# Four of the seven first-layer products of a field-crossing network in three float32r passes

## The chip, the cores and the metric

The program runs on one core of one Trainium2 chip. A NeuronCore has five engines that run their own instruction lists and meet only at semaphores: TensorE (PE in the profile; its weight loads are PEld), VectorE (DVE), ScalarE (ACT), GpSimd (POOL) and SyncE (SP), which here only starts transfers. The metric is the device time of one execution in microseconds. Three executions of the kernel before took 1312.2, 1314.68 and 1315.1 us; the median, 1314.68, is the time before.

## The reference

For 1024 examples, 39 embedding rows of 16 numbers each are gathered from 39 tables. Three layers of a compressed interaction network follow, then a small tower. With `e` of shape (1024, 39, 16):

```python
for W in [f0, f1, f2]:                      # f0: (39*39, 128), f1 and f2: (128*39, 128)
    z = einsum('bfd,bgd->bfgd', x0, xk).reshape(b, f * g, d)
    cur = einsum('bpd,pm->bmd', z, W)       # 128 maps
    outs.append(cur)
    xk = cur
result = sum(concatenate(outs, axis=1), axis=-1)        # (1024, 384)
h = relu(concat([result, dense_ctx]) @ W_top1 + b_top1) # 400 -> 512
h = relu(h @ W_top2 + b_top2)                           # 512 -> 256
y = h @ W_top3                                          # 256 -> 1
```

Everything is float32.

## The kernel before, in words

The batch is cut into 8 tiles of 128 examples, and each tile into 4 chunks of 32. A chunk has 32 x 16 = 512 columns (example and embedding element), one PSUM bank wide. There are 32 chunks, `g` = 0 to 31; `c` = g % 4 is the chunk's place in its tile.

**First layer.** The products of pairs of fields are symmetric, so the kernel keeps the pairs (f, f + delta) for delta 0 to 20: 21 deltas in 7 groups of 3, 3 x 39 = 117 rows each. For each group `i` SP's queue loads the shifted rows into `pairs[:, i, :]` (117 x 512), DVE multiplies them in place by the unshifted rows `same` (L724), and PE multiplies by the 117 x 128 weights `ws[:, i, :]` and accumulates the seven in the bank `ps_l1` (`front` of TensorE, L409 to L414). This is a plain float32 matmul; the profile shows it as two instructions. Then ACT rounds the bank to float32r (`x1h`, L596), and DVE makes the residue `x1l` (L730) and the sums over the 16 elements (L735).

**Second layer.** It works in 20 slots per chunk, `u` = 0 to 19: two halves of ten field groups (four fields each; the tenth has three). In each slot PE fills two banks of a ring of six (`ps_ring`); each bank takes three float32r passes, high x high, high x low, low x high (L436 to L438). The field's values then scale the parts of the bank. In eight of the 20 slots (groups 0, 2, 5 and 7 of each half) ACT does it (L612), and POOL folds the results (L379, and at the end of a half L383, L387 and L395). In the other twelve DVE does it and accumulates (L755, L758), eight instructions for the two banks, which alternate between them, so both banks come free at the end of the eight. PE may enter a bank only when what was put in it six turns before has been read (`emptied`, L416 to L420).

**Third layer and tower.** In `gram_of` PE takes one float32 matmul for 8 examples (L446), four per chunk, which also use banks of the ring. The third layer's 39 matmuls of a tile (L457) and the tower (L473, L482, L492) are spread over the next tile's slots: they stand in the second part of its first chunk (c = 0, from u = 15), in c = 1, and a little in c = 2. The chunks c = 2 and c = 3 and the first 15 slots of c = 0 hold almost nothing but the two first layers.

**Order.** Each engine's list is written out by hand, slot after slot. In chunk g PE's product `i` of the first layer of chunk g + 1 stands after the second-layer passes of slot 2i, at u = 0, 2, ..., 12 (`L1_AT`). DVE makes the pairs of chunk g + 2 at u = 6, 8, ..., 18 (`MULT_AT`), behind its own products of that slot, and the residue and sums of chunk g + 1 at u = 15. Chunks 0 and 1 have a start-up order of their own (`FIRST_MULT_AT`, `FIRST_L1_AT`), because their pairs must be made in the same span. SP's reload of `pairs[:, i, :]` waits for the count of `s_l1` that product i raises (L319).

Of the kernel before, what the change touches and what calls it, by code (L numbers as in the profile page):

```python
# [5 lines left out]
F32 = mybir.dt.float32  # L6
F32R = mybir.dt.float32r
I32 = mybir.dt.int32
U32 = mybir.dt.uint32
ALU = mybir.AluOpType  # L10
# [3 lines left out]
P = 128  # L14
# [6 lines left out]
ALL = TILES * CHUNKS  # L21
N = CHUNK_B * DIM
DELTAS = 3
ROWS = DELTAS * FIELDS
PAIRS = 7
# [14 lines left out]
SLOTS = HALVES * GROUPS  # L40
TSLOTS = CHUNKS * SLOTS
ON_ACT = (0, 2, 5, 7)
NA = len(ON_ACT)
RING = 6
LATER = 2
FC = FIELDS + 1
HID1, HID2, CTX = 512, 256, 16
# [40 lines left out]
def mults_at(g, u):  # L88

    early = [(n + 1, at.index(SLOTS * g + u)) for n, at in enumerate(FIRST_MULT_AT)  # L90
             if SLOTS * g + u in at]
    n = g + 2
    if len(FIRST_MULT_AT) < n < ALL and u in MULT_AT:
        early.append((n, MULT_AT.index(u)))
    return early


def column(f):
# [4 lines left out]
def place(j):  # L103

    return j // GROUPS, j % GROUPS
# [29 lines left out]
def build(nc, t_ids, t_first, t_table, t_ctx, t_wu, t_wl, t_w1, t_w2, t_top1, t_b1, t_top2, t_b2, t_top3,  # L135
          t_ident, t_mask, x0_dram, xt_dram, t_out):
    with ExitStack() as ctx:
        def sb(name, shape, dt=F32):
            return ctx.enter_context(nc.sbuf_tensor(name, shape, dt))
# [4 lines left out]
        def sem(name):  # L144
            return ctx.enter_context(nc.semaphore(name))
# [3 lines left out]
        ws = sb("ws", [ROWS, PAIRS, P])  # L149
# [11 lines left out]
        first = sb("first", [P, GATHERS], I32)  # L161
# [3 lines left out]

        same = sb("same", [ROWS, 2, N])
        pairs = sb("pairs", [ROWS, PAIRS, N])
        x0t = sb("x0t", [P, 3, 4, UNITS, GATHERS])
        x1h = sb("x1h", [P, 2, N], F32R)
        x1l = sb("x1l", [P, 2, N], F32R)  # L170
# [17 lines left out]

        ps_ring = [bank(f"ps_ring{i}") for i in range(RING)]
        ps_l1 = bank("ps_l1")  # L190
# [19 lines left out]
        s_ws = sem("s_ws")  # L210
# [2 lines left out]
        s_ones = sem("s_ones")  # L213
        s_zeros = sem("s_zeros")
        s_z1 = sem("s_z1")
        s_l1 = sem("s_l1")
        s_x1h = sem("s_x1h")
        s_x1l = sem("s_x1l")
# [32 lines left out]
        def gathered(n):  # L251

            return s_emb[n % AHEAD], LAND * GATHERS * (n // AHEAD + 1)

        def later_at(q, a):
            return ((NA - 1) * q + a - 1) % LATER

# [18 lines left out]
        def ring(*what):  # L276
            return ps_ring[turn_of[what] % RING]

# [129 lines left out]
        def _(pe):  # L408
            def front(n, i):  # L409
                if i == 0:  # L410
                    wait(pe, s_sums, n)
                pe.wait_ge(s_z1, PAIRS * n + i + 1)
                nc.tensor.matmul(ps_l1[:, :], ws[:, i, :], pairs[:, i, :],  # L413
                                 start=(i == 0), stop=(i == PAIRS - 1)).then_inc(s_l1, 1)  # L414

            def emptied(*what):  # L416

                e = turn_of[what] - RING
                if e >= 0:
# [146 lines left out]
        def _(act):  # L566
# [13 lines left out]
            def spread_rows(n):  # L580

                wait(act, s_xt_dram, LAND * n)
                if n >= 2:
# [6 lines left out]
                              spread[:, :, :].rearrange("p i k -> p (i k)")  # L590
                              ).then_inc(s_xt_dram, LAND)

            def take_high(n):
                act.wait_ge(s_l1, PAIRS * (n + 1))
                wait(act, s_y, 2 * SLOTS * (n - 1))
                nc.scalar.copy(x1h[:, n % 2, :], ps_l1[:, :]).then_inc(s_x1h, 1)  # L596

            def products(j):
                q, k = place(j)
                g, h = q // 2, q % 2  # L600
                if k == ON_ACT[0]:
                    wait(act, s_x2t, q - 1)
                    act.wait_ge(*x0t_there(g))
                a = ON_ACT.index(k)
                if a > 0 and (NA - 1) * q + a - 1 >= LATER:
                    act.wait_ge(s_fold, folded((NA - 1) * q + a - 1 - LATER))
                to = later[:, later_at(q, a), :, :] if a else prod[:, q % 2, :, :]
                for i in range(2):
                    act.wait_ge(s_y, 2 * j + i + 1)
                    for f in fields_of(k):  # L610
                        n = f - GF * k
                        ins = nc.scalar.mul(to[:, i, P * n:P * n + P],  # L612
                                            ring("y", j, i)[:, P * n:P * n + P],
                                            x0t[:, g % 3, f % 4, 2 * h + i, f // 4:f // 4 + 1])
                    ins.then_inc(s_prod, 1)
# [71 lines left out]
            for g in range(ALL):  # L687
                t, c = g // CHUNKS, g % CHUNKS
                for u in range(SLOTS):
                    ut = SLOTS * c + u  # L690
                    j = SLOTS * g + u
                    if place(j)[1] in ON_ACT:
                        products(j)
                    if g == 0 and u == SECOND_STORE_AT:
                        store(2)
                    if u == SPREAD_AT and g + 2 < ALL:
                        spread_rows(g + 2)
                    if u == STORE_AT and g + 3 < ALL:
                        store(g + 3)
                    if g + 1 < ALL and u == (HIGH_AT if g else FIRST_HIGH_AT):  # L700
                        take_high(g + 1)
                    if g > 0 and u - 1 in gram_at(c):
                        take_gram(g - 1, gram_at(c).index(u - 1))
                    if u in DIAG_AT:
                        spread_fields(g, DIAG_AT.index(u))
                    if t > 0:
                        tail(t, ut)
                    if ut == CTX_AT:
                        act.wait_ge(s_zeros, 1)
                        wait(act, s_h1_ps, t)  # L710
                        act.dma_start(ctxt[0:CTX, :], t_ctx[t]).then_inc(s_ctx, LAND)
# [7 lines left out]
        def _(dve):  # L719
# [7 lines left out]
            def take_low(n):  # L727
                t, c = n // CHUNKS, n % CHUNKS
                dve.wait_ge(s_x1h, n + 1)
                nc.vector.tensor_tensor(x1l[:, n % 2, :], ps_l1[:, :],  # L730
                                        x1h[:, n % 2, :].bitcast(F32), ALU.subtract
                                        ).then_inc(s_x1l, 1)
                if c == 0:
                    wait(dve, s_sum1, t)
                nc.vector.tensor_reduce(sum1_next[:, CHUNK_B * c:CHUNK_B * c + CHUNK_B],  # L735
                                        ps_l1[:, :].rearrange("p (b i) -> p b i", i=DIM),
                                        AX_X, ALU.add).then_inc(s_sums, 1)

            def products(j):
                q, k = place(j)  # L740
# [47 lines left out]
            for g in range(ALL):  # L788
                t, c = g // CHUNKS, g % CHUNKS
                for u in range(SLOTS):  # L790
                    j = SLOTS * g + u
                    if place(j)[1] not in ON_ACT:
                        products(j)
                    for n, i in mults_at(g, u):
                        front(n, i)
                    if g + 1 < ALL and u == (LOW_AT if g else FIRST_LOW_AT):
                        take_low(g + 1)
                    if SLOTS * c + u == SUM1_AT:
                        move_sums(t)
# [55 lines left out]
```

## Time and profile before

| | |
|---|---|
| median of three executions | 1314.68 us |
| profiled execution, its own time | 1315.27 us |
| its span, first to last instruction | 1313.5 us |
| mean granted clock of TensorE | 0.995 of full speed |
| PE busy | 97% of the span, 5616 matmul instructions |
| PEld busy | 74% |
| DVE busy | 79%, 3248 instructions |
| ACT busy | 57%, 2572 instructions |
| POOL busy | 75%, 708 instructions |
| chain that ended last | PE 84%, DVE 10%, issue 3% |

Busy is the share of the span in which an engine ran something. Matmuls overlap each other, so the length of one says little and the distance from start to start says what it costs. The chain is followed back from the last instruction: each piece of it is either what released the next or what stood before it on the same engine.

### The profile page before, as it was taken

What the parts mean: (1) busy time and instruction counts of PE and PEld (TensorE: products, weight loads), DVE (VectorE), ACT (ScalarE), POOL (GpSimd) and SP (SyncE); (2) the same over time, 40 slices, a digit from 0 to 9 for tenths busy, and PEclk for the clock granted to TensorE, in tenths of its full rate; (3) what the DMA queues carried; (4) which work ended last, traced back from release to release, by engine and by line L of the source; (5) the groups of instructions that cost most, each with busy time, mean ns of one, the idle gap of its engine ahead of it and who ended that gap; (6) DMA issues with size and microseconds to landing.
All of it is one profiled execution on the core that took longest, in us unless ns stands there. A gap on an engine that the chain in (4) does not pass through costs nothing.

```text
span 1313.5 us, 19924 instructions
## 1 busy us (share of the span) xinstructions
PE 1270.3 (97%) x5616; PEld 973.4 (74%) x5616; DVE 1039.5 (79%) x3248; ACT 752.9 (57%) x2572; POOL 988.3 (75%) x708
## 2 busy tenths in 40 slices
PE   2898999999999999999999999999999999999998
PEld 2566777877777777777778877787777877777777
DVE  3798988678886888778887788868898678886783
ACT  1455666466654666556665566655666466654672
POOL 6889888768886788858886788867888768853563
PEclk9898999999999999999999999999999999999999
DMA  5543332123222432223222242222222134222000
GB/s 178 117 99 82 94 96 64 53 50 70 62 56 57 45 73 61 63 48 64 60 63 56 48 70 64 64 45 56 63 63 63 53 51 68 62 54 55 2 1 1
DMA packets 182084, 81.91 MB, mean 62 GB/s; under 512 B 139740, under 2 KB 151005, under 8 KB 181975
## 3 DMA queue, kind: packets, MB, share of 16 engines
q1 hardware_dynamic: 103518, 70.80, 21.4%
q10 hardware_dynamic: 68216, 7.29, 3.9%
q0 software_dynamic: 10240, 2.58, 2.8%
q8 instruction: 44, 0.72, 0.2%
q14 instruction: 66, 0.53, 0.1%
HBM read 74.12 MB, written 6.49 MB: 61 GB/s over the span
## 4 chain that ended last, share of the span: by engine, by line
PE 84%; DVE 10%; issue 3%; DMA 1%; POOL 1%; ACT 0%; SPq 0%; ACTq 0%; POOLq 0%; DVEq 0%
PE ps_ring L437 57%; PE ps_l L413 14%; DVE acc L758 8%; PE ps_mlp L457 5%; PE ps_ring L446 4%; PE ps_mlp L473 2%; PE ps_mlp L482 1%; DVE x1l L730 1%; POOL emb L359 1%; DVE sum_next L735 1%; DVE pairs L724 1%; PE ps_mlp L522 1%; DMA pairs<-x_dram 1%; DMA x_dram<-emb 0%; DMA emb<-in_table,rows_of 0%
## 5 line engine op out<-in xcount | busy, mean ns | idle before, releaser
L758 DVE SCALAR_TENSOR_TENSOR acc<-ps_ring,x0t,acc 128x128 f32<-128x128 f32 x2816 | 769.5, 343 | 184.2 <-PE ps_ring L437 184.1
L379 POOL TENSOR_TENSOR prod<-prod,later 128x1024 f32<-128x1024 f32 x192 | 460.1, 2396 | 226.2 <-ACT later L612 224.3
L437 PE MATMUL ps_ring<-wh,x1h 128*128 128x512 f32 (+1 forms) x1280 | 599.5, 468 | 13.4 <-DVE acc L758 10.7
L612 ACT ACTIVATE later<-ps_ring,x0t 128x128 f32<-128x128 f32 x1536 | 417.0, 383 | 333.4 <-PE ps_ring L437 321.7
L437 PE MATMUL ps_ring<-wl,x1h 128*128 128x512 f32 (+1 forms) x1280 | 500.1, 391 | 0.0
L437 PE MATMUL ps_ring<-wh,x1l 128*128 128x512 f32 (+1 forms) x1280 | 499.3, 390 | 0.0
L359 POOL DMA_INDIRECT emb<-in_table,rows_of x320 | 328.5, 1027 | 66.9 <-issue 39.0
L437 PEld LDWEIGHTS ps_ring<-wh,x1h 128*128 128x128 f32 x1280 | 242.3, 189 | 104.7 <-issue 36.0
L437 PEld LDWEIGHTS ps_ring<-wl,x1h 128*128 128x128 f32 x1280 | 242.7, 190 | 77.5 <-issue 34.7
L437 PEld LDWEIGHTS ps_ring<-wh,x1l 128*128 128x128 f32 x1280 | 241.5, 189 | 52.1
L413 PE MATMUL ps_l<-pairs,ws 117*128 117x512 f32 x448 | 229.6, 595 | 0.7 <-DVE pairs L724 0.7
L724 DVE TENSOR_TENSOR pairs<-pairs,same 117x512 f32<-117x512 f32 x224 | 213.6, 956 | 14.3 <-DMA pairs<-x_dram 14.3
L612 ACT ACTIVATE prod<-ps_ring,x0t 128x128 f32<-128x128 f32 x512 | 139.1, 382 | 147.7 <-PE ps_ring L437 147.7
L622 ACT ACTIVATE diag<-x0t,mask 128x160 f32<-128x160 f32 x256 | 116.7, 628 | 3.1 <-ACT y L668 3.1
L383 POOL TENSOR_TENSOR prod<-prod 128x512 f32<-128x512 f32 x64 | 100.3, 1568 | 5.0
L413 PEld LDWEIGHTS ps_l<-pairs,ws 117*128 117x128 f32 x448 | 85.0, 190 | 23.2 <-DVE pairs L724 2.8
L446 PE MATMUL ps_ring<-diag,x2t 128*128 128x320 f32 x256 | 89.5, 432 | 1.2 <-POOL x2t L395 1.2
L457 PEld LDWEIGHTS ps_mlp<-gram,w 128*128 128x128 f32 x546 | 74.9, 191 | 18.8 <-issue 13.5
L755 DVE TENSOR_SCALAR acc<-ps_ring,x0t 128x128 f32<-128x128 f32 x128 | 44.3, 348 | 41.9 <-PE ps_ring L437 39.7
L457 PE MATMUL ps_mlp<-gram,w 128*128 128x128 f32 x546 | 75.6, 274 | 0.0
L634 ACT COPY gram<-ps_ring 128x320 f32<-128x320 f32 x128 | 58.8, 460 | 17.6 <-PE ps_ring L446 14.5
L446 PEld LDWEIGHTS ps_ring<-diag,x2t 128*128 128x128 f32 x256 | 48.0, 189 | 27.4 <-issue 18.1
(46 smaller groups left out, 362.3 us busy)
## 6 DMA issues: line engine op xcount, KB each, us to landing
pairs<-x_dram SPq DMA_DIRECT2D x221, 234.0 KB
same<-x_dram SPq DMA_DIRECT2D x32, 234.0 KB
emb<-in_table,rows_of POOLq DMA_INDIRECT x320
xt_dram<-spread ACTq DMA_DIRECT2D x32, 80.0 KB
x0t<-xt_dram SPq DMA_DIRECT2D x32, 80.0 KB, 3.1
gram<-in_w SPq DMA_DIRECT2D x3, 832.0 KB, 7.9
w<-in_w SPq DMA_DIRECT2D x13, 192.0 KB, 3.2
x_dram<-emb ACTq DMA_DIRECT2D x32, 72.0 KB, 2.6
```

The source lines that it names most:

```text
L359: pool.indirect_dma_start(emb[0:m, n % AHEAD, k, :], None, t_table, bass.IndirectOffsetOnAxis(ap=rows_of[0:m, n, k:k + 1].bitcast(U32), ax ...
L379: nc.gpsimd.tensor_tensor(part, part, later[:, later_at(q, a), :, :], ALU.add).then_inc(s_fold, 1)
L383: nc.gpsimd.tensor_tensor(part[:, :, 0:2 * P], part[:, :, 0:2 * P], part[:, :, 2 * P:4 * P], ALU.add).then_inc(s_fold, 1)
L413: nc.tensor.matmul(ps_l1[:, :], ws[:, i, :], pairs[:, i, :], start=(i == 0), stop=(i == PAIRS - 1)).then_inc(s_l1, 1)
L437: mm = nc.tensor.matmul(out, x[:, g % 2, P * s:P * s + P], w[:, cols], start=(m == 0), stop=(m == 2))
L446: nc.tensor.matmul(ring("gram", g, s)[:, 0:FC * UB], x2t[:, g % 2, s, :], diag[:, g % 2, s, :, :].rearrange("p f b -> p (f b)"), start=Tru ...
L457: mm = nc.tensor.matmul(ps_mlp[:, 0:P], w2[:, f, :], gram[:, column(f), :], start=(f == 0), stop=(f == FIELDS - 1))
L612: ins = nc.scalar.mul(to[:, i, P * n:P * n + P], ring("y", j, i)[:, P * n:P * n + P], x0t[:, g % 3, f % 4, 2 * h + i, f // 4:f // 4 + 1])
L622: ins = nc.scalar.mul(diag[:, g % 2, :, :, b].rearrange("p s (j k) -> p j s k", j=4), x0t[:, g % 3, :, :, :], mask[:, b:b + 1])
L634: nc.scalar.copy(gram[:, :, at:at + UB], ring("gram", g, s)[:, 0:FC * UB].rearrange("p (f b) -> p f b", b=UB)).then_inc(s_gram, 1)
L724: nc.vector.tensor_tensor(pairs[:, i, :], pairs[:, i, :], same[:, n % 2, :], ALU.mult).then_inc(s_z1, 1)
L758: nc.vector.scalar_tensor_tensor(to, src, x0, to, ALU.mult, ALU.add).then_inc(s_acc, 1)
```

## The change

Of the seven first-layer products of chunks 2 to 31, numbers 1, 3, 5 and 6 are no longer one float32 matmul but three float32r passes, as in the second layer. ACT rounds the pairs to `zh`, DVE subtracts to get the residue `zl`, with three buffers for each. The weights are split in the same way, once, in chunk 0. The other three products, and all seven of chunks 0 and 1, stay as they were.

```diff
+SPLIT = (1, 3, 5, 6)
+SPLIT_FROM = 2
+SPLIT_HIGH_AT = (17, 1, 5, 7)
+SPLIT_LOW_AT = (20, 4, 8, 10)
+SPLIT_W_AT = 12
+Z_BUFS = 3
+def splits_at(g, u, at):
+    made = []
+    for v, slot in enumerate(at):
+        n = g + 1 if v else g + (2 if slot < SLOTS else 1)
+        if slot % SLOTS == u and SPLIT_FROM <= n < ALL:
+            made.append((n, v))
+    return made
...
             def front(n, i):
                 if i == 0:
                     wait(pe, s_sums, n)
-                pe.wait_ge(s_z1, PAIRS * n + i + 1)
-                nc.tensor.matmul(ps_l1[:, :], ws[:, i, :], pairs[:, i, :],
-                                 start=(i == 0), stop=(i == PAIRS - 1)).then_inc(s_l1, 1)
+                first, last = i == 0, i == PAIRS - 1
+                if n >= SPLIT_FROM and i in SPLIT:
+                    v = SPLIT.index(i)
+                    if n == SPLIT_FROM and v == 0:
+                        pe.wait_ge(s_wsl, 1)
+                    pe.wait_ge(s_zl, split_turn(n, v) + 1)
+                    b = split_buf(n, v)
+                    for m, (w, z) in enumerate(((wsh, zh), (wsl, zh), (wsh, zl))):
+                        mm = nc.tensor.matmul(ps_l1[:, :], w[:, v, :], z[:, b, :],
+                                              start=(first and m == 0), stop=(last and m == 2))
+                    mm.then_inc(s_l1, 1)
+                else:
+                    pe.wait_ge(s_z1, PAIRS * n + i + 1)
+                    nc.tensor.matmul(ps_l1[:, :], ws[:, i, :], pairs[:, i, :],
+                                     start=first, stop=last).then_inc(s_l1, 1)
...
+            def take_z_high(n, v):
+                act.wait_ge(s_z1, PAIRS * n + SPLIT[v] + 1)
+                e = split_turn(n, v) - Z_BUFS
+                if e >= 0:
+                    act.wait_ge(s_l1, PAIRS * (SPLIT_FROM + e // len(SPLIT))
+                                + SPLIT[e % len(SPLIT)] + 1)
+                nc.scalar.copy(zh[:, split_buf(n, v), :], pairs[:, SPLIT[v], :]
+                               ).then_inc(s_zh, 1)
...
                     if place(j)[1] in ON_ACT:
                         products(j)
+                    for n, v in splits_at(g, u, SPLIT_HIGH_AT):
+                        take_z_high(n, v)
+                    if g == 0 and u == SPLIT_W_AT:
+                        split_w()
...
+            def take_z_low(n, v):
+                dve.wait_ge(s_zh, split_turn(n, v) + 1)
+                b = split_buf(n, v)
+                nc.vector.tensor_tensor(zl[:, b, :], pairs[:, SPLIT[v], :],
+                                        zh[:, b, :].bitcast(F32), ALU.subtract
+                                        ).then_inc(s_zl, 1)
...
                     if place(j)[1] not in ON_ACT:
                         products(j)
+                    if g == 0 and u == SPLIT_W_AT + 1:
+                        split_w()
+                    for n, v in splits_at(g, u, SPLIT_LOW_AT):
+                        take_z_low(n, v)
                     for n, i in mults_at(g, u):
                         front(n, i)
```

`take_z_high` and the first call site are ACT's, `take_z_low` and the second are DVE's. `split_w` is four copies of 117 x 128 on ACT (`wsh`) and four subtractions of the same size on DVE (`wsl`). The slots come out so for chunk g + 1: ACT rounds products 1, 3, 5 and 6 at u = 17 of the chunk before, and at u = 1, 5 and 7; DVE subtracts at u = 0, 4, 8 and 10; PE uses them at u = 2, 6, 10 and 12. At u = 8 and u = 10 the subtraction stands between DVE's products (at 8) and a multiplication of pairs (at both).

## Rows read from the trace of the kernel before

**Rows 1.** The page, busy time (share of span) and instructions of an engine.

```profile
PE 1270.3 (97%) x5616; PEld 973.4 (74%) x5616; DVE 1039.5 (79%) x3248; ACT 752.9 (57%) x2572; POOL 988.3 (75%) x708
```

**Rows 2.** Windows: stretch, length, busy PE, PEld, DVE, ACT, POOL, clock, DMA share, GB/s.

```profile
79.00:117.50 38.50, 34.16 (x133) 23.81 (x131) 38.50 (x103) 22.77 (x78) 35.58 (x25) 0.99 0.40 103
...
315.50:351.50 36.00, 35.72 (x143) 26.49 (x143) 31.91 (x104) 22.76 (x78) 30.87 (x23) 1.00 0.29 64
351.50:390.30 38.80, 38.80 (x174) 29.76 (x172) 32.94 (x107) 23.05 (x79) 32.08 (x24) 1.00 0.28 60
390.30:436.50 46.20, 46.20 (x242) 37.35 (x240) 32.21 (x102) 23.98 (x83) 30.40 (x22) 1.00 0.23 51
```

**Rows 3.** Waits, 140 to 1257 us: who for whom, us, times, longest.

```profile
PEld ps_ring L437 <- DVE acc L758: 13.4, 28, 0.7
```

**Rows 4.** Timeline of PE: start, length, what, [idle before, releaser].

```profile
320.55 1.02 PE L413 MATMUL ps_l<-pairs,ws 117*128 117x512 f32 x2
...
327.86 1.02 PE L413 MATMUL ps_l<-pairs,ws 117*128 117x512 f32 x2
...
335.37 1.02 PE L413 MATMUL ps_l<-pairs,ws 117*128 117x512 f32 x2
...
337.46 0.40 PE L437 MATMUL ps_ring<-wh,x1h 128*128 128x512 f32 x1
...
349.64 0.50 PE L437 MATMUL ps_ring<-wh,x1h 128*128 128x512 f32 x1 [0.28 <-DVE acc L758]
...
401.80 1.02 PE L413 MATMUL ps_l<-pairs,ws 117*128 117x512 f32 x2
402.66 0.83 PE L457 MATMUL ps_mlp<-gram,w 128*128 128x128 f32 x6
```

**Rows 5.** The chain that ended last: start, length, merged pieces.

```profile
321.57 2.79 PE ps_ring L437 x12
```

**Rows 6.** One line's instructions: duration ns min/median/max, first and last start.

```profile
L724 DVE TENSOR_TENSOR pairs<-pairs,same x224: 674/693/3306, 29.2 to 1223.2; 117x512 f32<-117x512 f32 x112
...
L730 DVE TENSOR_TENSOR x1l<-ps_l,x1h x32: 679/685/692, 37.5 to 1254.9; 128x512 fp32r<-128x512 f32 x32
...
L596 ACT CAST x1h<-ps_l x32: 585/587/637, 36.9 to 1250.1; 128x512 fp32r<-128x512 f32 x32
```

**Rows 7.** The page, costliest groups: busy, mean ns, idle before.

```profile
L724 DVE TENSOR_TENSOR pairs<-pairs,same 117x512 f32<-117x512 f32 x224 | 213.6, 956 | 14.3 <-DMA pairs<-x_dram 14.3
```

**Rows 8.** Timeline of DVE in the chunk that starts at 315.5.

```profile
318.93 0.77 DVE L755 TENSOR_SCALAR acc<-ps_ring,x0t 128x128 f32<-128x128 f32 x2
...
323.00 3.97 DVE L758 SCALAR_TENSOR_TENSOR acc<-ps_ring,x0t,acc 128x128 f32<-128x128 f32 x15 [0.35 <-PE ps_ring L437]
...
331.56 0.35 DVE L758 SCALAR_TENSOR_TENSOR acc<-ps_ring,x0t,acc 128x128 f32<-128x128 f32 x1 [0.35 <-PE ps_ring L437]
332.25 1.90 DVE L758 SCALAR_TENSOR_TENSOR acc<-ps_ring,x0t,acc 128x128 f32<-128x128 f32 x7 [0.34 <-PE ps_ring L437]
334.07 0.94 DVE L724 TENSOR_TENSOR pairs<-pairs,same 117x512 f32<-117x512 f32 x1
334.93 1.63 DVE L758 SCALAR_TENSOR_TENSOR acc<-ps_ring,x0t,acc 128x128 f32<-128x128 f32 x6
336.48 1.02 DVE L724 TENSOR_TENSOR pairs<-pairs,same 117x512 f32<-117x512 f32 x1
...
341.31 0.35 DVE L758 SCALAR_TENSOR_TENSOR acc<-ps_ring,x0t,acc 128x128 f32<-128x128 f32 x1 [0.45 <-PE ps_ring L437]
```

**Rows 9.** Timeline of POOL, the folds.

```profile
332.05 2.40 POOL L379 TENSOR_TENSOR prod<-prod,later 128x1024 f32<-128x1024 f32 x1
334.52 1.63 POOL L383 TENSOR_TENSOR prod<-prod 128x512 f32<-128x512 f32 x1
...
414.00 1.29 POOL L383 TENSOR_TENSOR prod<-prod 128x512 f32<-128x512 f32 x1
```

More of the change, by code:

```diff
@@ L167, in build @@
         pairs = sb("pairs", [ROWS, PAIRS, N])
+        zh = sb("zh", [ROWS, Z_BUFS, N], F32R)
+        zl = sb("zl", [ROWS, Z_BUFS, N], F32R)
+        wsh = sb("wsh", [ROWS, len(SPLIT), P], F32R)
+        wsl = sb("wsl", [ROWS, len(SPLIT), P], F32R)
         x0t = sb("x0t", [P, 3, 4, UNITS, GATHERS])
@@ L215, in build @@
         s_z1 = sem("s_z1")
+        s_zh = sem("s_zh")
+        s_zl = sem("s_zl")
+        s_wsh = sem("s_wsh")
+        s_wsl = sem("s_wsl")
         s_l1 = sem("s_l1")
@@ L253, in gathered, with split_turn, split_buf @@
             return s_emb[n % AHEAD], LAND * GATHERS * (n // AHEAD + 1)
+        def split_turn(n, v):
+            return len(SPLIT) * (n - SPLIT_FROM) + v
+        def split_buf(n, v):
+            return split_turn(n, v) % Z_BUFS
         def later_at(q, a):
@@ L591, in spread_rows, with split_w @@
                               ).then_inc(s_xt_dram, LAND)
+            def split_w():
+                act.wait_ge(s_ws, 1)
+                for v, i in enumerate(SPLIT):
+                    ins = nc.scalar.copy(wsh[:, v, :], ws[:, i, :])
+                ins.then_inc(s_wsh, 1)
+            def take_z_high(n, v):
[6 more added lines that the diff above has]
+                               ).then_inc(s_zh, 1)
             def take_high(n):
@@ L737, in take_low, with split_w @@
                                         AX_X, ALU.add).then_inc(s_sums, 1)
+            def split_w():
+                dve.wait_ge(s_wsh, 1)
+                for v, i in enumerate(SPLIT):
+                    ins = nc.vector.tensor_tensor(wsl[:, v, :], ws[:, i, :],
+                                                  wsh[:, v, :].bitcast(F32), ALU.subtract)
+                ins.then_inc(s_wsl, 1)
+            def take_z_low(n, v):
[4 more added lines that the diff above has]
+                                        ).then_inc(s_zl, 1)
             def products(j):
```

## The prediction, made before the changed kernel ran

> **What bounds the kernel now.** Begin with the page: PE is busy 97% of the span, the next engine, DVE, 79% [rows 1]. A busy PE need not be a full one, so the next view is the timeline. A float32 product that starts at 401.80 is followed by the next work at 402.66, and the passes of the second layer follow each other without a gap, twelve in 2.79 us [rows 4, 5]. So PE is the bound almost everywhere, and what is taken from its list should come off the time, unless another engine is close behind. The windows by chunk say where one is. In the chunk from 315.5 to 351.5, one with little of the third layer in it, DVE is busy 31.9 of 36.0 us; in the two next, which carry the third layer, 32.9 of 38.8 and 32.2 of 46.2; in the start, 79 to 117.5, it is busy all of 38.5 while PE works 34.2 [rows 2]. The waits confirm it: between 140 and 1257 us PE's loads wait for DVE 28 times, 13.4 us in all, never over 0.7 [rows 3]. Half of the chunks therefore have a DVE that is already late once per chunk: there PE starts at 349.64 after an idle time that ends with DVE's last product [rows 4]. The recorded idle time, 0.28, is short because matmul records overlap; counted in starts, the pass before began 0.23 + 0.44 earlier, so the stall is 0.44.
>
> **The gain on PE.** A float32 product costs 402.66 - 401.80 = 0.86 us [rows 4]. A float32r pass costs 2.79 / 12 = 0.2325, three 0.70 [rows 5]. I take that for 117 rows too. Four products in each of 30 chunks: 120 x 0.1625 = 19.5 us, or 0.65 per chunk. That is the ceiling. From here on the sum is what is given back.
>
> **ACT.** Four copies of 512 columns per chunk. The nearest row, the same rounding out of PSUM, is 0.59 [rows 6]; 2.4 us in an engine busy 22.8 of 36 [rows 2]. They stand behind ACT's products of their slot and ahead of idle time, so nothing for the path; the last of the bounds is that a copy delays a bank's release by 0.59 once a chunk (at u = 17, where a copy of the third layer's bank is queued behind it). I take 0.
>
> **DVE.** The subtraction has two inputs in SBUF and 117 x 512 elements, as the multiplication of pairs has: least 0.67, median 0.69, mean 0.956 [rows 6, 7]. A like subtraction with one input in PSUM is 0.69 and never more [rows 6]. Successors start 0.08 before the end (334.93 against 334.07 + 0.94 [rows 8]), so a residue occupies 0.60 to 0.88: 2.4 to 3.5 us per chunk, on top of 31.9 in a chunk that would like to be 35.35 long. It fits by 0 to 1 us, so where it stands decides.
>
> The difference between 0.69 and 0.956 is GpSimd. The multiplication of 334.07 ends at 335.01, 0.56 after POOL's fold that began at 332.05 ended; and the next fold, begun at 334.52, lasts 1.63 where another of its kind needs 1.29 [rows 8, 9]. Each waits for the other's whole instruction. The Trainium skill says just this (SBUF — State Buffer, Who interferes with whom): a VectorE instruction with two SBUF inputs contends with a GpSimd instruction that reads SBUF, and the one that starts first holds the shared ports to its end. By that rule all 120 residues are exposed, and all 120 of ACT's copies are not; the trace agrees for the multiplications. It does not say who goes first when a DVE instruction follows another while POOL waits.
>
> Now lay the four residues into the chunk from 315.5.
> - u = 0: DVE is free of slot 19 at 318.93; one wait of 0.5 and the work end by 320.0, and PE wants product 1 at 320.55 [rows 4, 8]. Nothing. Slot 1 starts 1.0 later and has that much slack before slot 3.
> - u = 4: DVE ends the slot at 323.00 + 3.97 = 326.97, less 0.16; the residue ends 327.5, product 3 is wanted at 327.86 - 0.16 = 327.70 [rows 4, 8]. A margin of 0.2, and 0 is taken.
> - u = 8: slot 8 ran from 331.56 to 334.07; two products shorter it ends at 333.75. The fold, 332.05 to 334.45 before, moves by less, to about 334.3 (it follows ACT and a gather), so the residue ends at 334.86. PE wants product 5 at 335.37 - 0.32 = 335.05. Then multiplication (0.60) and slot 9 (1.55) end at 336.93, and the bank is free some 0.15 before. PE wants it at 337.46 - 0.49 = 336.97. No stall, by 0.2 [rows 4, 8, 9].
> - u = 10: residue behind one more fold as the multiplication of 336.48 is today (1.02, thus 0.4 of wait), to 337.9; multiplication to 338.5, slot 11 (2.25) to 340.7, multiplication of u = 12 to 341.3. Slot 13 would have begun at 341.31 - 0.65 = 340.66. But there DVE waits between its first and second bank; that wait takes up 0.54. It is 0.1 late, so the stall of 0.44 at the chunk's end becomes 0.54 [rows 4, 8].
>
> Such a chunk therefore keeps 0.55 of its 0.65. There are 15 of them (c = 2 and c = 3, chunks 2 to 30). The seven c = 0 have the same first half and slack behind: they lose 0.05. In the seven c = 1 the residue of u = 8 meets the fold of 414.00, which takes 1.29 [rows 9], so 0.2 to 0.3 is lost; 0.25 taken. Given back: 15 x 0.1 + 7 x 0.05 + 7 x 0.25 = 3.6.
>
> **The start.** Chunk 1 is bound by DVE [rows 2], so its 0.65 is not gained and its four residues cost in full, 2.4 to 3.5 (the mean of 0.956 again; waits there are longer, up to the maximum of 3.3 for one [rows 6]); 3.5 taken. The weights' split, four subtractions of 128 columns, is a quarter of a residue each with a fixed part: 0.6 to 1.2 in all, 0.9 taken. Together 5.05.
>
> **Sum.** 19.5 - 3.6 - 5.05 = 10.85. From the profiled execution's own 1315.3 (span 1313.5 and 1.8 around it) 1304.4; the median is 0.6 below it, so I predict 1304 us. Its own range, with the margins of 0.2 either way in each chunk, is 1299 to 1311.
>
> **Rivals.**
> *POOL gets in between (slower).* The place is u = 8, between residue and multiplication. POOL's half fold is waiting then. If it takes the ports when the residue releases them, the multiplication waits 1.29 [rows 9]; slot 9 ends that later, the margin of 0.2 becomes a stall of 0.9 at the first bank of slot 9, 1.15 in c = 0, 0.85 in c = 1. Net per chunk +0.25, +0.5, +0.2: 3.8 + 3.5 + 1.4, and 4.4 for the start: +13, 1328. It decides from the point where it costs over 0.65 per chunk. For it: POOL's fold follows 0.07 behind the one before, it is always waiting then. Against: at 334.45 it was the other one, DVE, that got in between two folds [rows 8, 9]. The skill's rule named above gives no order, which is why this stands at nearly even terms.
> *DVE becomes the bound of all 15 light chunks.* If lateness moves its multiplications under the 2.40 folds, they go as chunk 1 does, 38.5 us against 36: +37, about 1350. For it: chunk 1 itself. Against: by the layout above DVE catches up at slot 13.
> *Full gain.* The residues fall between folds and only the start costs its least: 1315 - 19.5 + 1.5 = 1297. Against: mean 0.956 for today's seven.
> *PE waits for the residues.* The margins of 0.2 at u = 4 and u = 8 fail by 0.3 to 0.5 each: the 10.85 is used up, 1314 to 1318. It is also where the case ends that a float32r pass of this shape is dearer than 0.2325 (at 0.28 no gain is left).
>
> **How the numbers follow.** Forecast 0.47, POOL in between 0.28, DVE bound 0.07, full gain 0.08, PE waits 0.10. Range 1297 to 1331: it takes in the POOL case and the full gain, and leaves out the DVE-bound one and the edges. Faster or slower by 0.2% (2.6 us) is what can be told from no change. Faster: forecast less its upper edge, and full gain, 0.54. Same: half of PE waits, the forecast's edge, 0.12. Slower: 0.34.
>
> **What would show it.** PE busy falls by 15 to 20 us in any case. Right: the second-layer passes after slot 11 start as soon as those before them end, light chunks are 35.4 to 35.6 long, DVE waits for PE at slot 13. Wrong: a stall on DVE of about 1 us in the second bank of slot 11; multiplications at u = 8 of 1.9 instead of 0.7; residues' mean over 1.2; idle time of the first-layer passes ended by `zl`; light chunks over 36.0.

## The result: slower by 1.3%

The changed kernel takes 1331.4 us (median of four executions, 1329.8 to 1333.9) against 1314.3 before: a ratio of 1.0129 with a 95% interval of 1.0117 to 1.0142. I had said 1304, in a range that ended at 1331. The direction was wrong, the time lies 0.4 us outside, and it is 3.4 us from the time of the rival in which POOL gets in between (1328).

### The profile page after: what moved, and what is told of

It reads as the page before. It is cut to its first block, busy times and chain, and to the rows that moved or that the text cites. A ratio compares the mean times of both kernels' runs of the same rounds, so it can differ in the third digit from the quotient of the medians.

```text
span 1329.1 us, 20530 instructions
## 1 busy us (share of the span) xinstructions
PE 1266.1 (95%) x5736; PEld 988.3 (74%) x5736; DVE 1140.4 (86%) x3372; ACT 816.9 (61%) x2696; POOL 1038.2 (78%) x708
## 4 chain that ended last, share of the span: by engine, by line
PE 69%; DVE 20%; issue 5%; ACT 2%; DMA 1%; POOL 1%; ACTq 1%; SPq 0%; POOLq 0%; DVEq 0%
PE ps_ring L479 49%; DVE acc L833 14%; PE ps_l L450 5%; PE ps_mlp L499 5%; PE ps_l L455 5%; DVE pairs L785 4%; PE ps_ring L488 3%; PE ps_mlp L515 2%; ACT later L669 1%; PE ps_mlp L524 1%; POOL emb L389 1%; DVE x1l L791 1%; PE ps_mlp L564 1%; DVE sum_next L796 1%; DMA pairs<-x_dram 1%
## 5 line engine op out<-in xcount | busy, mean ns | idle before, releaser
L833 DVE SCALAR_TENSOR_TENSOR acc<-ps_ring,x0t,acc 128x128 f32<-128x128 f32 x2816 | 768.9, 341 | 126.2 <-PE ps_ring L479 124.7
L409 POOL TENSOR_TENSOR prod<-prod,later 128x1024 f32<-128x1024 f32 x192 | 461.8, 2405 | 184.9 <-ACT later L669 182.7
L479 PE MATMUL ps_ring<-wh,x1h 128*128 128x512 f32 (+1 forms) x1280 | 575.9, 450 | 26.8 <-DVE acc L833 21.9
L479 PE MATMUL ps_ring<-wl,x1h 128*128 128x512 f32 (+1 forms) x1280 | 499.5, 390 | 0.0
L479 PE MATMUL ps_ring<-wh,x1l 128*128 128x512 f32 (+1 forms) x1280 | 498.1, 389 | 0.0
L389 POOL DMA_INDIRECT emb<-in_table,rows_of x320 | 344.3, 1076 | 66.8 <-issue 38.2
L479 PEld LDWEIGHTS ps_ring<-wh,x1h 128*128 128x128 f32 x1280 | 241.4, 189 | 120.3 <-DVE acc L833 38.5
L479 PEld LDWEIGHTS ps_ring<-wl,x1h 128*128 128x128 f32 x1280 | 241.9, 189 | 62.5 <-issue 18.1
L479 PEld LDWEIGHTS ps_ring<-wh,x1l 128*128 128x128 f32 x1280 | 240.9, 188 | 52.7
L785 DVE TENSOR_TENSOR pairs<-pairs,same 117x512 f32<-117x512 f32 x224 | 217.8, 974 | 13.8 <-DMA pairs<-x_dram 13.8
L810 DVE TENSOR_TENSOR zl<-pairs,zh 117x512 fp32r<-117x512 f32 x120 | 113.0, 941 | 0.0
L455 PE MATMUL ps_l<-pairs,ws 117*128 117x512 f32 x208 | 106.7, 597 | 0.8 <-DVE pairs L785 0.8
L413 POOL TENSOR_TENSOR prod<-prod 128x512 f32<-128x512 f32 x64 | 100.6, 1572 | 5.0
L425 POOL TENSOR_TENSOR x2t<-prod,acc 128x256 f32<-128x256 f32 x64 | 74.6, 1166 | 9.9 <-issue 8.5
L647 ACT CAST zh<-pairs 117x512 fp32r<-117x512 f32 x120 | 80.3, 669 | 1.5 <-DVE pairs L785 1.5
```

The lines of the kernel that those rows point to most:

```text
L389: pool.indirect_dma_start(emb[0:m, n % AHEAD, k, :], None, t_table, bass.IndirectOffsetOnAxis(ap=rows_of[0:m, n, k:k + 1].bitcast(U32), ax ...
L409: nc.gpsimd.tensor_tensor(part, part, later[:, later_at(q, a), :, :], ALU.add).then_inc(s_fold, 1)
L413: nc.gpsimd.tensor_tensor(part[:, :, 0:2 * P], part[:, :, 0:2 * P], part[:, :, 2 * P:4 * P], ALU.add).then_inc(s_fold, 1)
L455: nc.tensor.matmul(ps_l1[:, :], ws[:, i, :], pairs[:, i, :], start=first, stop=last).then_inc(s_l1, 1)
L479: mm = nc.tensor.matmul(out, x[:, g % 2, P * s:P * s + P], w[:, cols], start=(m == 0), stop=(m == 2))
L785: nc.vector.tensor_tensor(pairs[:, i, :], pairs[:, i, :], same[:, n % 2, :], ALU.mult).then_inc(s_z1, 1)
```

## The profile after

The page of the changed kernel, busy time and instructions, the chain by engine, and four of the costliest groups. In this kernel L479 is the second layer's passes, L833 and L830 are DVE's products, L785 is the multiplication of pairs, L810 the residue, L647 ACT's rounding, L409 POOL's long fold (1024 columns), L413 and L417 its two short ones (512 and 256 columns; I call the first the half fold), and L425 its addition that ends a half:

```profile
PE 1266.1 (95%) x5736; PEld 988.3 (74%) x5736; DVE 1140.4 (86%) x3372; ACT 816.9 (61%) x2696; POOL 1038.2 (78%) x708
...
PE 69%; DVE 20%; issue 5%; ACT 2%; DMA 1%; POOL 1%; ACTq 1%; SPq 0%; POOLq 0%; DVEq 0%
...
L785 DVE TENSOR_TENSOR pairs<-pairs,same 117x512 f32<-117x512 f32 x224 | 217.8, 974 | 13.8 <-DMA pairs<-x_dram 13.8
L810 DVE TENSOR_TENSOR zl<-pairs,zh 117x512 fp32r<-117x512 f32 x120 | 113.0, 941 | 0.0
L425 POOL TENSOR_TENSOR x2t<-prod,acc 128x256 f32<-128x256 f32 x64 | 74.6, 1166 | 9.9 <-issue 8.5
L647 ACT CAST zh<-pairs 117x512 fp32r<-117x512 f32 x120 | 80.3, 669 | 1.5 <-DVE pairs L785 1.5
```

DVE has 101 us more of work than in [rows 1], near the top of the bounds (72 to 106), and its share of the chain has doubled from 10% to 20%. The residue's mean, 0.941, is close to that of the multiplication in [rows 7], 0.956. PE is busy 4 us less than before, not the 15 to 20 I named as certain. A busy PE counts overlapping records, and these change with stalls: in experiment six, which has the same passes and no stall at slot 11, PE is busy 16.6 us less than before.

The windows of one tile's chunks (c = 3, 0, 1), and of the start, as in [rows 2]:

```profile
79.00:117.50 38.50, 35.38 (x137) 24.69 (x137) 38.50 (x103) 22.83 (x76) 35.56 (x26) 1.00 0.38 96
317.70:354.30 36.60, 35.55 (x148) 26.95 (x147) 35.13 (x107) 24.91 (x82) 32.57 (x23) 1.00 0.27 63
354.40:393.40 39.00, 38.59 (x177) 30.44 (x176) 36.01 (x110) 25.14 (x83) 33.65 (x24) 1.00 0.26 60
393.40:440.90 47.50, 46.32 (x244) 37.84 (x243) 36.42 (x106) 26.23 (x87) 32.40 (x22) 1.00 0.22 49
```

The c = 3 chunk is 0.6 longer than before by these windows, and DVE is busy 35.1 us of it. For a finer measure I compared the start of every bank's second pass in the two traces, because the second pass has no idle time of its own ahead of it; by that measure the chunk is 0.70 longer. PE in the same chunk:

```profile
338.77 0.40 PE L479 MATMUL ps_ring<-wl,x1h 128*128 128x512 f32 x1
339.01 0.39 PE L479 MATMUL ps_ring<-wh,x1l 128*128 128x512 f32 x1
340.18 0.50 PE L479 MATMUL ps_ring<-wh,x1h 128*128 128x512 f32 x1 [0.78 <-DVE acc L833]
340.52 0.39 PE L479 MATMUL ps_ring<-wl,x1h 128*128 128x512 f32 x1
...
353.30 0.34 PE L479 MATMUL ps_ring<-wl,x1h 128*128 128x384 f32 x1
353.48 0.34 PE L479 MATMUL ps_ring<-wh,x1l 128*128 128x384 f32 x1
353.81 0.44 PE L479 MATMUL ps_ring<-wh,x1h 128*128 128x384 f32 x1
354.09 0.34 PE L479 MATMUL ps_ring<-wl,x1h 128*128 128x384 f32 x1
```

The banks of slot 11 should be 0.70 apart; they are 1.75 (338.77 to 340.52). That is the bank of [rows 4] at 337.46, with a stall of 1.05. The banks of slot 19 are 0.79 apart instead of 0.53, which is 0.26 more. On the other side, each product in three passes saves PE 0.15. So the chunk gains 1.05 + 0.26 - 4 x 0.15 = 0.71 us.

DVE and POOL at slots 8 to 10 of that chunk:

```profile
336.00 1.14 DVE L810 TENSOR_TENSOR zl<-pairs,zh 117x512 fp32r<-117x512 f32 x1
337.06 1.77 DVE L785 TENSOR_TENSOR pairs<-pairs,same 117x512 f32<-117x512 f32 x1
338.76 1.63 DVE L833 SCALAR_TENSOR_TENSOR acc<-ps_ring,x0t,acc 128x128 f32<-128x128 f32 x6
340.31 0.67 DVE L810 TENSOR_TENSOR zl<-pairs,zh 117x512 fp32r<-117x512 f32 x1
340.91 0.68 DVE L785 TENSOR_TENSOR pairs<-pairs,same 117x512 f32<-117x512 f32 x1
```

```profile
334.17 2.41 POOL L409 TENSOR_TENSOR prod<-prod,later 128x1024 f32<-128x1024 f32 x1
336.65 1.63 POOL L413 TENSOR_TENSOR prod<-prod 128x512 f32<-128x512 f32 x1
...
340.55 1.77 POOL L425 TENSOR_TENSOR x2t<-prod,acc 128x256 f32<-128x256 f32 x1
```

The residue begins at 336.00, waits for the fold that ends at 336.58, and ends 0.56 after it, as laid out. The multiplication begins at 337.06 and should end at 337.7; it ends at 338.83, 0.55 after the half fold (336.65 + 1.63 = 338.28). POOL got in between. DVE's products of slot 9 come 1.1 us late, and PE stops at slot 11, where it needs the bank that they free.

ACT, in front of the last bank of slot 19:

```profile
350.74 2.18 ACT L669 ACTIVATE later<-ps_ring,x0t 128x128 f32<-128x128 f32 x8 [1.17 <-PE ps_ring L479]
352.76 0.67 ACT L647 CAST zh<-pairs 117x512 fp32r<-117x512 f32 x1
353.27 0.48 ACT L691 COPY gram<-ps_ring 128x320 f32<-128x320 f32 x1
```

The copy that frees the third layer's bank begins 0.51 later than it would behind the products alone, and PE starts at 353.81, when it has ended.

**The whole sum.** Read in the same way for every chunk:

- the start (chunks 0 and 1): -0.1;
- 14 chunks with c = 2 or 3, called light chunks below: +0.68 to +0.79 each (the first, chunk 2, +0.44), together 10.0;
- seven chunks with c = 0: +0.19 each (0.61 lost at slot 12 and 0.18 at slot 14), 1.3;
- seven chunks with c = 1: +0.26 each (0.35 lost where PE waits for the residue of product 5 itself, 0.49 at slot 11), 1.8;
- three chunks (9, 14 and 21) in which the last bank of slot 19 came 0.9 to 1.2 later still: 3.1;
- chunk 30: -0.5.

Together +15.6, which is the spans' difference (1329.1 - 1313.5). Chunk 30 is an experiment that the kernel makes by itself: it has residues, but no pairs of a later chunk to multiply, and nothing is lost at slot 11. It does not decide alone, because DVE also has seven multiplications less there.

## Experiments

Two theories were put against each other. Theory 1: an instruction's cost depends on what stands beside it at the ports that DVE and POOL share; at slot 8 POOL's half fold gets in. Theory 2: DVE's added volume costs wherever it stands. Beside each run the kernel before ran on the same chip, with medians of 1314.6 to 1315.2; the ratios below are to it.

**One: the residue apart from its neighbour**

```diff
-SPLIT_LOW_AT = (20, 4, 8, 10)
+SPLIT_LOW_AT = (20, 4, 7, 10)
```

> The residue of product 5 moves from slot 8, where it stands right before a multiplication of pairs, to slot 7, where DVE has no products of its own. Theory 1 (POOL's fold gets in between residue and multiplication at slot 8, and PE then waits 1.05 us at the second bank of slot 11 in the chunks c = 2 and 3, 0.6 in c = 0, 0.5 in c = 1): these stalls go, 13 x 1.05 + 7 x 0.6 + 7 x 0.5 = 21 us, and the time is 1310 us, below before. The multiplication at slot 8 has a mean near 1.0 instead of 1.8. Theory 2 (the volume of 120 residues on DVE costs, wherever they stand): DVE's work is the same, so 1328 to 1334.

1332.9 us, ratio 1.0133 (1.0112 to 1.0153). By its time theory 2 had won. By its trace it had not: in the chunks c = 0, 1 and 2 the stalls of slots 11 and 12 were gone, and they were 0.44, 0.60 and 0.34 shorter than before the change. (The multiplication of slot 8 now waits alone; its mean there is 1.29, against 1.64 in the changed kernel and the 1.0 expected.) But six c = 3 chunks were 3.6 to 3.7 longer, and the first 2.5. DVE, then POOL, then PE in one of them:

```profile
338.70 1.17 DVE L840 COPY sum<-sum_next 128x128 f32<-128x128 f32 x1
339.79 0.59 DVE L830 TENSOR_SCALAR acc<-ps_ring,x0t 128x128 f32<-128x128 f32 x2
340.31 1.63 DVE L833 SCALAR_TENSOR_TENSOR acc<-ps_ring,x0t,acc 128x128 f32<-128x128 f32 x6
341.86 3.26 DVE L785 TENSOR_TENSOR pairs<-pairs,same 117x512 f32<-117x512 f32 x1
...
339.02 0.75 POOL L425 TENSOR_TENSOR x2t<-prod,acc 128x256 f32<-128x256 f32 x1
342.17 2.39 POOL L409 TENSOR_TENSOR prod<-prod,later 128x1024 f32<-128x1024 f32 x1
...
346.99 0.73 PE L479 MATMUL ps_ring<-wh,x1h 128*128 128x512 f32 x1 [2.21 <-DVE acc L833]
347.51 0.63 PE L479 MATMUL ps_ring<-wl,x1h 128*128 128x512 f32 x1
347.94 0.63 PE L479 MATMUL ps_ring<-wh,x1l 128*128 128x512 f32 x1
```

The copy of the sums (`move_sums`, once per tile, at slot 10 of c = 3) takes 1.17 instead of the 0.21 it takes in the kernels before and after: it waits for POOL's addition, though it has a single input. Because of this delay of 1 us the multiplication of slot 12 starts only at 341.86, and it waits for the whole of a fold that is recorded from 342.17 on. One collision is gone and another has come.

The 3.6 has a second part, TensorE's clock. After the stall the passes stand 0.43 apart instead of 0.23, and the window (columns as in [rows 2]) shows the lower of the two granted levels, 1.2 instead of 2.4 GHz:

```profile
347.10:350.50 3.40, 3.40 (x8) 2.66 (x9) 3.40 (x12) 1.14 (x4) 0.67 (x1) 0.50 0.26 28
```

The six chunks at 3.6 to 3.7 each have such a stretch of 3.4 us behind their stall; the one at 2.5 has a stall of the same kind and no such stretch. So the collision costs 2.5 per tile, and the clock 1.1 to 1.2 more in six of seven, some 7 us of the run. All four executions have a mean granted clock of 0.987 to 0.990, where the kernel before has 0.995 to 1.0.

**Two: the mirror image.** The multiplication moves instead, the residue stays at 8.

```diff
-MULT_AT = (6, 8, 10, 12, 14, 16, 18)
+MULT_AT = (6, 7, 10, 12, 14, 16, 18)
```

> The residue stays at slot 8 and its neighbour moves instead: the multiplication of pairs 1 of the chunk after next goes from slot 8 to slot 7. Theory 1 (it is the pair of two-input instructions back to back while a fold waits): the stall at slot 11 goes here too, 1309 to 1314 us. Theory 2 (volume): 1328 to 1334. A third reading, that the residue at slot 8 alone makes DVE late because it waits for the rest of the 2.4 us fold: half of the gain only, about 1320.

1331.8 us, ratio 1.0134 (1.0112 to 1.0156). The same picture: the stalls of slots 11 and 12 are gone (in c = 1 the wait for product 5 stays), and each c = 3 chunk is 2.5 to 3.7 longer, all of it from slot 15 on: 2.5 to 2.6 in the three without a stretch of lower clock, 3.6 to 3.7 in the four with one. Both ways of parting the two end their stall, and both open the other. The residue still waits for the long fold at slot 8 here, so that wait alone does not make the stall of slot 11.

**Three: PE's gain by itself**

```diff
-                    pe.wait_ge(s_zl, split_turn(n, v) + 1)
+                    pe.wait_ge(s_zh, split_turn(n, v) + 1)
...
-                    for m, (w, z) in enumerate(((wsh, zh), (wsl, zh), (wsh, zl))):
+                    for m, (w, z) in enumerate(((wsh, zh), (wsl, zh), (wsh, zh))):
...
-                    for n, v in splits_at(g, u, SPLIT_LOW_AT):
-                        take_z_low(n, v)
```

> The four products stay in three float32r passes and ACT still rounds, but DVE makes no residues of the pairs: the third pass reads the rounded pairs again, so the output lacks the low part of the pairs. It prices PE's gain with ACT's copies, without DVE's part. Both theories: 30 chunks x 0.60 = 18 us (the passes of the changed kernel start 0.70 apart from the next work, not 0.86) less 13 x 0.26 for the copy of the third layer's bank that ACT's rounding delays at slot 17: 1299 to 1301 us. If it is above 1306, something other than the residues costs, and both theories are short.

1303.8 us, ratio 0.9911 (0.9895 to 0.9928). 3 us above what was expected: two late banks of slot 19 (2.3 us) stay in it, and each c = 0 chunk keeps 0.44 of 0.60 because of the 0.18 lost at slot 14. That loss is there without any residue; its cause was not looked for. PE's gain is there, and the 120 residues as placed cost 1331.4 - 1303.8 = 28 us.

**Four: the added work without PE's gain**

```diff
-                    for m, (w, z) in enumerate(((wsh, zh), (wsl, zh), (wsh, zl))):
-                        mm = nc.tensor.matmul(ps_l1[:, :], w[:, v, :], z[:, b, :],
-                                              start=(first and m == 0), stop=(last and m == 2))
+                    mm = nc.tensor.matmul(ps_l1[:, :], ws[:, i, :], pairs[:, i, :],
+                                          start=first, stop=last)
```

> The four products are single float32 matmuls again, as before the change, but ACT's roundings and DVE's residues are still made and PE still waits for them; their results are not used. It prices the added DVE and ACT work without PE's gain. Theory 1: PE wants the bank of slot 11 0.45 later than in the changed kernel, so the stalls there are 0.6 in 13 chunks, 0.15 in seven, 0 in seven; with slot 19's 0.26 x 13 and what is left of the late copies this is +12 to +15 us, 1326 to 1330. Theory 2 (DVE's volume sets the time of the light chunks whatever PE does): 1331, as the changed kernel.

1338.3 us, ratio 1.0178 (1.0156 to 1.0199): a miss of both theories, by 8 and 7 us. I had let PE want the bank of slot 11 0.45 later with DVE's lateness unchanged. But two of the three products ahead of that bank stand before slot 8, so DVE gets the work of slot 8 later too. Only the third gives slack, 0.15, and the residue waits 0.2 less for the long fold (0.94 long in the c = 3 chunk looked at, against 1.14). The stalls that result are 0.7 to 0.8 at slot 11 (c = 2, 3), 0.45 at slot 12 (c = 0) and 0.7 in two parts (c = 1). PE's gain of 18 us is worth only 6 to 7 when the stall stands behind it.

**Five: both collisions removed**

```diff
-SUM1_AT = 70
+SUM1_AT = 62
...
-SPLIT_LOW_AT = (20, 4, 8, 10)
+SPLIT_LOW_AT = (20, 4, 7, 10)
```

> Residue of product 5 at slot 7, and DVE's copy of the 16-element sums (move_sums) moved from slot 10 to slot 2 of the chunk c = 3. With the residue at 7 alone the stall of slot 11 was gone but every c = 3 chunk lost 3.6 us: the copy waited 1 us for POOL, and the multiplication of slot 12 then started 0.3 us before the record of a 2.4 us fold and waited for all of it (3.26 us). Theory 1 (collisions at the shared ports, set by where each instruction stands): that chunk now goes like c = 2, 0.33 shorter than before; per tile -0.33 - 0.33 - 0.43 - 0.60 = -1.7, seven tiles -11.8, three late copies of the bank at slot 19 +3: 1304 to 1307 us. Theory 2 (DVE's volume; a stall removed comes back elsewhere): 1325 to 1333.

1304.2 us, ratio 0.9922 (0.9905 to 0.9938). Every c = 3 chunk now is 0.32 to 0.38 shorter than before, and the clock does not fall there. DVE's list is that of the changed kernel but for the place of two instructions, and 27 us went with these two. Theory 2 falls.

**Six: and slot 19's stall.** As five, with

```diff
-SPLIT_HIGH_AT = (17, 1, 5, 7)
+SPLIT_HIGH_AT = (18, 1, 5, 7)
```

> As r7_copy_early, and ACT's rounding of product 1 goes from slot 17 to slot 18, behind the copy of the third layer's bank instead of ahead of it. Theory 1: the 0.26 us at the last bank of slot 19 goes in 13 chunks and the late ones of 1 us too: 6 us less, 1299 to 1302. If slot 19's stall has another cause: as r7_copy_early. Theory 2: 1325 to 1333.

1299.4 us, ratio 0.9885 (0.9868 to 0.9901), as expected. Light chunks are 0.60 shorter than before, which is all of the gain (c = 0 keeps 0.44). From chunk 2 on this trace is 5.4 us shorter than that of experiment five. The window of one of them, and its instructions at slots 6 to 8:

```profile
314.40:349.80 35.40, 35.13 (x148) 27.27 (x147) 34.40 (x108) 24.91 (x82) 31.17 (x23) 1.00 0.28 67
...
328.66 1.34 DVE L785 TENSOR_TENSOR pairs<-pairs,same 117x512 f32<-117x512 f32 x1
329.92 0.68 DVE L810 TENSOR_TENSOR zl<-pairs,zh 117x512 fp32r<-117x512 f32 x1
330.52 2.26 DVE L833 SCALAR_TENSOR_TENSOR acc<-ps_ring,x0t,acc 128x128 f32<-128x128 f32 x8
332.70 1.10 DVE L785 TENSOR_TENSOR pairs<-pairs,same 117x512 f32<-117x512 f32 x1
```

DVE is busy 34.4 of 35.4 us and late nowhere. The residue at 329.92 stands behind a multiplication that had waited, but POOL has a gather there and no fold to get in with.

**Seven and eight: controls.** Only the copy of the sums moved, in the changed kernel and in the one before.

> The changed kernel with only the copy of the sums moved from slot 10 to slot 2 of c = 3; the residue stays at 8. Theory 1: the copy of slot 10 did not collide there (0.21 us), the stall of 1.05 us at slot 11 stays: 1329 to 1333. Theory 2: no change, 1331. If it falls by over 5 us, the copy was the cause all along.

> The kernel before with the copy of the sums moved alike. It tells whether the copy's place is worth anything without the change: 1313 to 1316 by both theories, since DVE waits for PE at slots 11 and 13 there.

1329.5 (1.0111, 1.0094 to 1.0128) and 1314.8 (1.0005, 0.9995 to 1.0014). The copy's place matters only when the residue or the multiplication stands at slot 7.

**Nine: the half fold taken away.** The base here and in ten is the changed kernel with the copy of the sums moved (1329.5). POOL's two short folds of each half add 8 columns only, so the output lacks the rest.

```diff
-SUM1_AT = 70
+SUM1_AT = 62
...
-                    nc.gpsimd.tensor_tensor(part[:, :, 0:2 * P], part[:, :, 0:2 * P],
-                                            part[:, :, 2 * P:4 * P], ALU.add
+                    nc.gpsimd.tensor_tensor(part[:, :, 0:4], part[:, :, 0:4],
+                                            part[:, :, 2 * P:2 * P + 4], ALU.add
...
-                    nc.gpsimd.tensor_tensor(part[:, :, 0:P], part[:, :, 0:P],
-                                            part[:, :, P:2 * P], ALU.add
+                    nc.gpsimd.tensor_tensor(part[:, :, 0:4], part[:, :, 0:4],
+                                            part[:, :, P:P + 4], ALU.add
```

> Base is after_copy_early (1329.5: the changed kernel, residue at slot 8, with the copy of the sums moved). POOL's two last folds of a half, 512 and 256 columns, work on 8 columns only, so the output is wrong; DVE, ACT and PE do the same work as in the base. Theory 1 (the half fold of 1.29 us gets in between residue and multiplication): nothing is left that could, the stalls at slots 11 and 12 go, 21 us less, 1306 to 1311. Rival (the residue's own wait for the 2.4 us fold at slot 8, or DVE's volume): the base's time, 1324 to 1331.

1297.8 us, ratio 0.9865 (0.9848 to 0.9881). DVE and POOL at slot 8:

```profile
333.08 1.14 DVE L810 TENSOR_TENSOR zl<-pairs,zh 117x512 fp32r<-117x512 f32 x1
334.14 0.68 DVE L785 TENSOR_TENSOR pairs<-pairs,same 117x512 f32<-117x512 f32 x1
...
331.25 2.41 POOL L409 TENSOR_TENSOR prod<-prod,later 128x1024 f32<-128x1024 f32 x1
333.74 0.54 POOL L413 TENSOR_TENSOR prod<-prod 128x8 f32<-128x8 f32 x1
```

The residue waits as in the changed kernel (1.14); the multiplication behind it does not (0.68 against 1.77), and the stall of slot 11 is gone in every chunk. That is theory 1's mechanism, with DVE's list that of the base. The time fell 32 us below the base, 8 us more than I had expected. The trace does not explain that: it is of the slowest of five executions (1304.9 us, mean granted clock 0.995), and from chunk 2 on it goes chunk for chunk as that of experiment five. The others took 1296.5 to 1300.6 at 0.997 to 0.999. Chunks 0 and 1, whose folds are shortened as well, are where they could differ, but this is not shown.

**Ten: the other order at slot 8.** Again with `SUM1_AT` 62.

```diff
-                    for n, v in splits_at(g, u, SPLIT_LOW_AT):
-                        take_z_low(n, v)
                     for n, i in mults_at(g, u):
                         front(n, i)
+                    for n, v in splits_at(g, u, SPLIT_LOW_AT):
+                        take_z_low(n, v)
```

> Base is after_copy_early (1329.5). At each slot DVE makes the multiplication of pairs first and the residue second; at slot 8 the residue is now what waits for the half fold. Theory 1: DVE is as late for slot 11 as in the base, and PE also waits about 1.6 us for product 5 itself (1.5 in c = 1, 0.8 in c = 0), of which the stall at slot 11 takes up 1.05, 0.5 and 0.6: 13 x 0.6 + 7 x 1 + 7 x 0.3 = 17 us more, 1340 to 1350. Theory 2 (volume): no change, 1329.

1348.0 us, ratio 1.0252 (1.0235 to 1.0269), as expected. Now the residue is the second of the pair and takes 1.76, and PE comes 1.5 us late past product 5 (1.2 in c = 0, 1.35 in c = 1). The theory of volume had named 1329.

**Eleven: experiment two with the other two edits.** `MULT_AT` with 7 for 8, `SUM1_AT` 62, `SPLIT_HIGH_AT` from 18.

> The other way to part the two: residue at slot 8, multiplication at slot 7, with the copy of the sums at slot 2 and the first rounding at slot 18. Theory 1: as r7_copy_early_h18 (1299.4) but for the residue's wait for the rest of the fold, which cost 0.2 in c = 1: 1299 to 1303. If above 1310, a collision of another kind, as the 3.26 us of slot 12, has come with it.

1302.0 us, ratio 0.9902 (0.9885 to 0.9918). It does not matter which of the two leaves slot 8.

**Twelve: one product more.** As six, with

```diff
-SPLIT = (1, 3, 5, 6)
-SPLIT_HIGH_AT = (18, 1, 5, 7)
-SPLIT_LOW_AT = (20, 4, 7, 10)
+SPLIT = (1, 2, 3, 5, 6)
+SPLIT_HIGH_AT = (18, 0, 2, 5, 7)
+SPLIT_LOW_AT = (20, 2, 4, 7, 10)
```

> r7_copy_early_h18 with product 2 in three float32r passes as well: ACT rounds it at slot 0, DVE makes the residue at slot 2, where it waits for PE. Theory 1 (what counts is where a residue stands): another 30 x 0.15 = 4.5 us, 1294 to 1297. Theory 2 (DVE is nearly full, 35.3 of 35.4 us): DVE becomes late again, 1300 or more.

1296.4 us, ratio 0.9858 (0.9841 to 0.9874): the fastest of all, 1.4% below before and 2.6% below the changed kernel, with 30 residues more on DVE.

## Why the prediction was wrong

- **PE's gain** was nearly right: 0.70 for three passes of 117 rows, and 0.15 saved per product instead of 0.1625, so a ceiling of 18 us instead of 19.5. Experiment six collects nearly all of it.
- **The failed step is u = 8.** The layout there was right to 0.1 us up to the residue's end. Then it put the multiplication's 0.60 right behind, that is, it took DVE to keep the ports. POOL took them. (In c = 1 the residue waits for the half fold itself, and the still shorter fold L417 goes ahead of the multiplication.) Experiments one, two, nine and ten each move or remove one member of that meeting, and in the trace of each the stall behaves as follows from it (the times of one and two hid it behind the second collision). It cost 1.05, 0.61 and 0.49 in the three kinds of chunk: 14 x 1.05 + 7 x 0.61 + 7 x 0.49 = 22 us, where the forecast had 3.6 for all it gave back in the chunks.
- **The smaller losses** add up to 10.5 us. The wait for product 5 in c = 1 had been put at 0.25 and was 0.35 (2.5 us). Slot 19 took 6.7 and slot 14 of c = 0 took 1.3. Together with the 22.4, and less PE's gain of 17.4 in these 29 chunks, that makes 15.5 of the 15.6.
- **The rival had the mechanism,** and the signs named for it came: a stall of 1 us in the second bank of slot 11, and a multiplication at slot 8 of 1.77 (1.9 was named). It put the stalls at 0.9 (light), 1.15 (c = 0) and 0.85 (c = 1). They were 1.05, 0.61 and, with the wait for product 5, 0.84. The 0.9 was also wrong as a sum: a fold of 1.29 less the margin of 0.2 is 1.09. I had written that nothing gives the order, and had put 0.47 to 0.28 the wrong way round. The one piece of evidence I used, DVE getting in between two folds, is about the engine that waits; at slot 8 POOL is the one that waits. Read so, the row spoke for the rival. Even that reading is no rule: at slot 10 POOL waits and DVE goes twice (last section).
- **ACT was costed at nothing.** The case was named (a copy queued behind the rounding of slot 17) and its bound was 0.59 per chunk. The bank of slot 19 came 0.26 late in 14 chunks, and 3.1 us more in three. Experiment six prices the rounding's part at 4.7 us by the medians; 0.25 and 0.30 of the late banks in chunks 9 and 21 stay, so not all of that lateness was the rounding's. The rounding takes 0.67, not 0.59.
- **The start was costed at 5.05 and came out at -0.1, in part by luck of the clock.** Within chunk 1 the changed kernel falls 2.7 us behind by slot 18. There the kernel before has a long stall on DVE's products, and the changed kernel's is 2.1 shorter. Then TensorE's clock is at its lower level in the trace of before and not in that of after:

```profile
117.44 0.80 PE L437 MATMUL ps_ring<-wh,x1h 128*128 128x512 f32 x1 [3.10 <-DVE acc L758]
...
116.50:123.30 6.80, 5.87 (x15) 5.06 (x16) 6.18 (x21) 0.90 (x4) 6.47 (x5) 0.50 0.10 33
116.50:123.30 6.80, 5.58 (x24) 4.13 (x23) 6.80 (x20) 4.46 (x16) 6.52 (x5) 1.00 0.13 40
```

The timeline's line and the first window are of before, the second window is of after. The slower passes cost the kernel before 1.45 us up to the end of chunk 1 and 0.4 in chunk 2 (which is why that chunk has +0.44). Without them the start would have cost about 1.3 us, still much less than 5.05. Lost time of DVE is absorbed where PE would have stood anyway; that an added instruction can also take up a wait for POOL is likely, but no run took the start apart.
- **The start and ACT nearly cancel** (5.05 forecast and not paid, 6.7 paid and not forecast), so the rival's 1328 came close partly by luck.
- **What DVE carries was not the bound.** It went from 79% to 86% of the span in the slow kernel and to 88% in the fastest.

## What to carry to other kernels

When two engines wait for each other's whole instructions, price an added instruction by its neighbours, not by its length: lay out both lists in time, and look for two contending instructions back to back on one engine while the other has a long one pending. Part the pair with work that does not contend. When a moved instruction removes its stall and the time stays, compare the traces piece by piece before dropping the theory: the gain may have been lost at another place, which can be mended too. Read the granted clock there as well, since here a stall of 2.5 us often brought 1.1 us more.

## What the runs showed of the hardware

**Who goes next differed between two places, and the same way each time.** After 140 us the changed kernel has 55 places where DVE's residue is followed at once by a multiplication. In 27, all at slot 8, the residue had itself waited for a fold (1.13 to 1.51 long); one of POOL's short folds then went ahead of the multiplication in all 27, which was 1.21 to 1.78 long. In 28, all at slot 10, the residue ran free; the multiplication never waited (0.67 to 0.68), and it was POOL that waited for both: its addition at 340.55, shown above, takes 1.77 and one of its kind 0.74 alone, so it began only when both had ended. L425's mean went from 0.78 to 1.17. Whether it is the first instruction's wait that decides, or something else in which the two places differ, such as the kind of POOL's instruction, the runs do not separate. A wait of the first is not enough by itself: in experiment one the residue of slot 10 waited (1.04), POOL had a gather next and no fold, and the multiplication took 0.68.

**DVE can wait for a fold whose record starts later.** The multiplication at 341.86 of experiment one waited for all of a fold recorded from 342.17. Experiments one and two have 14 such cases, 3.26 to 3.28 long, each 0.29 to 0.31 ahead of the fold's record. A margin below 0.3 us against a record of POOL is no margin.

**A copy with one input can wait too.** The 128 x 128 float32 copy from SBUF to SBUF took 1.17 beside an addition of POOL's, in seven tiles of eight in experiments one and two, and 0.21 alone (L840). The products of DVE, whose large input is in PSUM, never waited in either kernel (0.333 to 0.353 before, 0.329 to 0.354 after).

**TensorE's granted clock fell behind stalls and did not return at once.** In experiment one it was 0.50 of full speed for 3.4 us behind a stall of 2.5 us in six tiles of seven; behind the stalls of 1.05 us of the changed kernel and of 1.5 us in experiment ten it stayed at 1.00.
